# Layer 2 of a graph network laid out in order, with node blocks taken up by the group of edges that completes them

## What was changed

The ends of the first 13 blocks are given in groups instead of iterations, each the same or earlier than before (112 to 107, 152 to 151, 184 to 184, 216 to 212 and so on to 384 to 379). Layer 2 gets what layers 0, 1 and 3 had: 384 groups unrolled, with narrower windows and the parts of 13 blocks between groups; only the last iteration and the last block stay in the general loop. GpSimd takes the indices of these groups from the resident list `idx_src` and not from small buffers that SyncE fills. The tests on `linear` (every layer but 2) fall away. The last iteration of layer 2 now issues four gathers for its padding group too, instead of one.

```diff
-BLOCK_ENDS = (14, 19, 23, 27, 30, 33, 35, 38, 40, 42, 44, 46, 48, 49)
+BLOCK_ENDS = (107, 151, 184, 212, 237, 259, 279, 298, 316, 333, 349, 364, 379)
...
-    NIT = ITERS - 1 - FIRST if linear else 0
+    NIT = ITERS - 1 - FIRST
     NG = NIT * PER
-    STEPS = NG if layer == 0 else PIECES * len(PANELS) if dense else 0
+    STEPS = PIECES * len(PANELS) if dense else NG
...
-        if layer == 0:
-            first_step[b] = (BLOCK_ENDS[b] - FIRST) * PER
+        if not dense:
+            first_step[b] = BLOCK_ENDS[b] - FIRST * PER
         else:
             ready = 0
             if b <= 7:
-                ends = min(BLOCK_ENDS[b] * PER, DENSE_1)
+                ends = min(BLOCK_ENDS[b], DENSE_1)
                 ready = PIECES * (2 + min(k for k, panel in enumerate(PANELS) if panel[0] + panel[1] >= ends))
-            if BLOCK_ENDS[b] * PER > DENSE_1:
+            if BLOCK_ENDS[b] > DENSE_1:
...
 # GpSimd
-                if mlp:
-                    with pool.Fori(0, load_passes(pool)) as p:
-                        with pool.Fori(0, ITERS - 1) as i:
-                            for g in range(PER):
-                                gather(p * ITERS + i, g)
                         for g in range(PER):
-                            gather(p * ITERS + (ITERS - 1), g, padding=(ITERS * PER - PER + g) * GE >= E)
-                else:
...
+                for q in range(NG):
+                    gather_group(q)
+                last = load_last(pool)
+                with pool.Fori(0, load_passes(pool)) as p:
+                    with pool.Fori(0, last) as i:
                         for g in range(PER):
+                            gather_slot(NIT + p * ITERS + i, p * ITERS + i, g)
...
 # SyncE, layer 2
+                    for q in range(NG):
+                        if q % PER == 0:
+                            bases = load_ordered(SP_ENGINE, q)
+                        load_attr_group(q)
+                        load_rcv_group(q, bases[q % PER])
...
 # ScalarE, layer 2
+                    for q in range(LAST_STEP):
+                        if q in part_at:
+                            node_part(*part_at[q])
+                        if q + 2 < NG:
+                            copy_flipped((q + 2) // PER, (q + 2) % PER, span_of(q + 2))
+                        if q < NG:
+                            relu(q // PER, q % PER)
+                        if q + 2 < NG:
+                            widen((q + 2) % PER, span_of(q + 2))
...
 # VectorE, layer 2
+                    for q in range(LAST_STEP):
...
+                            add_sender(q // PER, q % PER)
+                        if q + 3 < NG:
+                            select_group(q + 3)
+                        if 0 < q <= NG:
+                            add_sums((q - 1) // PER, (q - 1) % PER, bases[(q - 1) % PER], span_of(q - 1))
...
+                        if q in part_at:
+                            if part_at[q][0] == 0:
+                                dve.wait_ge(acc_added, min(q, NG) + 2)
+                            node_part(*part_at[q])
...
-                if linear:
-                    dve.wait_ge(acc_added, NG + 2)
...
+                dve.wait_ge(acc_added, NG + 2)
+                nc.vector.tensor_copy(window_iota, iota[:, :]).then_inc(shifted, 1)
+                dve.wait_ge(shifted, 2)
+                dve.wait_ge(stored, 16 * stores * (static_blocks + 1))
+                if mlp:
...
+                    for g in range(3):
+                        select(NIT, first, g)
...
 # TensorE, layer 2
+                    for q in range(LAST_STEP):
+                        if q in part_at:
+                            node_part(*part_at[q])
+                        if q + 2 < NG:
+                            flip_group(q + 2)
+                        if q + 1 < NG:
+                            hidden_group(q + 1)
+                        if q < NG:
+                            sum_up(q // PER, q % PER, span_of(q))
```

More of the change, by code:

```diff
@@ L389, in _ @@
                 link(nc.vector.tensor_scalar(double[:, :], group_of[:, :], float(DOUBLE_1), None, ALU.is_lt))
-                count_from(lowest, BLOCK_ENDS[0] * PER, 1.0)
-                for end in BLOCK_ENDS[1:NB - 1]:
-                    count_from(lowest, end * PER)
+                count_from(lowest, BLOCK_ENDS[0], 1.0)
+                for end in BLOCK_ENDS[1:]:
+                    count_from(lowest, end)
                 link(nc.vector.tensor_scalar(lowest[:, :], lowest[:, :], float(BLK), None, ALU.mult))
@@ L836, in layer_phase @@
     final = layer == 3
-    linear = not mlp
     dense = layer in (1, 3)
@@ L868, in layer_phase @@
     first_step = {}
-    for b in range(NB - 1 if linear else 0):
-        if layer == 0:
-            first_step[b] = (BLOCK_ENDS[b] - FIRST) * PER
+    for b in range(NB - 1):
+        if not dense:
+            first_step[b] = BLOCK_ENDS[b] - FIRST * PER
         else:
@@ L874, in layer_phase @@
             if b <= 7:
-                ends = min(BLOCK_ENDS[b] * PER, DENSE_1)
+                ends = min(BLOCK_ENDS[b], DENSE_1)
                 ready = PIECES * (2 + min(k for k, panel in enumerate(PANELS) if panel[0] + panel[1] >= ends))
-            if BLOCK_ENDS[b] * PER > DENSE_1:
+            if BLOCK_ENDS[b] > DENSE_1:
                 ready = max(ready, 1 + min(z for z in range(STEPS)
-                                           if DENSE_1 + groups_by[z] >= BLOCK_ENDS[b] * PER))
+                                           if DENSE_1 + groups_by[z] >= BLOCK_ENDS[b]))
             first_step[b] = ready
@@ L887, in layer_phase @@
     static_blocks = len(first_step)
-    LAST_STEP = max(list(part_at) + [STEPS + PIECES - 1]) + 1 if linear else 0
+    LAST_STEP = max(list(part_at) + [STEPS + PIECES - 1]) + 1
     idx_in = [sem(name + f"idx_in{g}") for g in range(PER)]
@@ L1073, in load_bases, with load_ordered @@
                     for v in values]
-        def load_ordered(group):
+        def load_ordered(engine_type, group):
             _, values = nc.values_load_multi_w_load_instructions(
-                env["ordered_row"][0:1, bass.ds(group, PER)], engines=[DVE_ENGINE], min_val=0, max_val=NPAD,
+                env["ordered_row"][0:1, bass.ds(group, PER)], engines=[engine_type], min_val=0, max_val=NPAD,
                 skip_runtime_bounds_check_because="the table holds nodes, or the spare columns behind them")
@@ L1084, in run @@
             n_passes = load_passes(eng)
[L1085 to L1088, removed]
+            last_block = load_last_block(eng)
+            first = load_first(eng)
+            first_block = load_first_block(eng)
+            schedule = control["schedule"]
             with eng.Fori(0, n_passes) as p:
@@ L1108, in _ @@
                 of = table[0] if mlp else table
[L1110 to L1120, removed]
                 def gather_group(q):
@@ L1141, in gather_slot @@
                         ).then_inc(gathered[g], 16)
-                if mlp:
-                    with pool.Fori(0, load_passes(pool)) as p:
-                        with pool.Fori(0, ITERS - 1) as i:
-                            for g in range(PER):
-                                gather(p * ITERS + i, g)
-                        for g in range(PER):
-                            gather(p * ITERS + (ITERS - 1), g, padding=(ITERS * PER - PER + g) * GE >= E)
-                else:
[L1151 to L1157, removed]
+                for q in range(NG):
[3 more added lines that the diff above has]
+                    with pool.Fori(0, last) as i:
+                        for g in range(PER):
+                            gather_slot(NIT + p * ITERS + i, p * ITERS + i, g)
             @block.sync
@@ L1206, in load_attr_group @@
                     j = g % SLOTS
-                    sp.wait_ge(attr_ready, q + 1)
+                    sp.wait_ge(flipped if mlp else attr_ready, q + 1)
                     if group == full:
@@ L1213, in load_attr_group, with load_rcv_group @@
                         sp.dma_start(attr[j][:, :], groups[min(group, full - 1)]).then_inc(attr_in[g], 16)
+                def load_rcv_group(q, base):
+                    span = span_of(q)
+                    sp.wait_ge(pre_ready, q + 1)
+                    sp.dma_start(rcv[q % SLOTS][0:span, :], table[1][bass.ds(base, span), :]
+                                 ).then_inc(rcv_in[q % PER], 16)
                 def store_frames(k):
@@ L1235, in _ @@
                         load_piece(s)
-                first = sp.snap(load_first(sp)) if linear else 0
+                first = sp.snap(load_first(sp))
                 for g in range(PER):
@@ L1252, in _ @@
                 if mlp:
-                    bases = load_bases(SP_ENGINE, 0, 0, SLOTS)
+                    for q in range(NG):
[3 more added lines that the diff above has]
+                        load_rcv_group(q, bases[q % PER])
+                    bases = load_bases(SP_ENGINE, 0, first * PER, SLOTS)
                     for g in range(SLOTS):
```

(92 more changed lines are left out.)

## The program it belongs to

```python
h = jnp.maximum(_layernorm(x, axis=-1), 0.0)          # ahead of each layer
# layer 0: messages by edge type
xproj = jnp.einsum('ni,rio->rno', h, weight)
x = x + segment_sum(xproj[etype, src], dst) + h_bias + h @ loop_weight
# layer 1: plain sum of senders
x = x + concatenate([h, segment_sum(h[src], dst)], axis=1) @ W.T + b
# layer 2: a small network on every edge
e = relu(concatenate([h[src], h[dst], edge_attr], axis=-1) @ W1 + b1)
m = segment_sum(e @ W2 + b2, dst) / maximum(degree, 1.0)[:, None]
x = x + m + (h @ Wn + bn)
# layer 3: linear in the sender and the edge
msg = concatenate([h[src], edge_attr], axis=1) @ W1 + b1
x = x + concatenate([h, segment_sum(msg, dst)], axis=1) @ W2 + b2
```

## Baseline

| what | value |
|---|---|
| time, median of 3 | 5,726.98 us (5,721.9 to 5,728.95) |
| profiled execution | 5,733.04 us, span 5,731.2 us |
| GpSimd (POOL) busy | 4,014.2 us, 70% |
| TensorE (PE) busy | 4,210.6 us, 73% |
| VectorE (DVE) busy | 2,432.6 us, 42% |
| ScalarE (ACT) busy | 2,072.7 us, 36% |
| mean granted TensorE clock | 0.839 of full speed |

### One profiled run, no edit

The page is one execution under the profiler, slowest core; times in us unless marked ns, Lnnn a source line. Parts: engine busy times, 40 slices in busy tenths (PEclk is TensorE's granted clock), DMA queues, the critical chain, the costliest instruction groups (busy, mean ns, idle before and its releaser), DMA issues. The chain is left out here.

```text
span 5731.2 us, 86379 instructions
## 1 busy us (share of the span) xinstructions
PE 4210.6 (73%) x24800; PEld 2675.3 (47%) x24815; DVE 2432.6 (42%) x6392; ACT 2072.7 (36%) x3761; POOL 4014.2 (70%) x4125
## 2 busy tenths in 40 slices
PE   5766667667777777689975666667777677768996
PEld 3343444443333333335554555555556555643444
DVE  6654444444444454344543223333333333334442
ACT  4533434444457777001112333334334334410000
POOL 0377777777777777577753777777777777757775
PEclk8866667777777788799986999999998989979997
DMA  5643333333344444567742333333333333356773
GB/s 179 245 82 77 81 80 89 86 91 87 89 109 132 125 139 136 181 234 254 264 142 55 79 80 79 82 79 82 83 82 85 82 83 83 85 178 230 264 268 96
DMA packets 626790, 724.54 MB, mean 126 GB/s; under 512 B 235557, under 2 KB 526858, under 8 KB 607084
## 3 DMA queue, kind: packets, MB, share of 16 engines
q1 hardware_dynamic: 427578, 506.86, 26.9%
q0 software_dynamic: 130976, 185.66, 15.5%
q10 hardware_dynamic: 67986, 28.96, 1.9%
HBM read 518.59 MB, written 201.58 MB: 126 GB/s over the span
## 5 line engine op out<-in xcount | busy, mean ns | idle before, releaser
L1128 POOL DMA_INDIRECT layer_msg<-rel_table,idx_rel x1536 | 1569.3, 1022 | 487.8 <-issue 464.2
L1117 POOL DMA_INDIRECT layer_msg<-snd_table,layer_idx x1565 | 1483.5, 948 | 607.4 <-issue 473.3
L1811 PE MATMUL layer_sum_ps<-layer_sel,layer_msg 128*128 128x128 f32 (+14 forms) x8192 | 983.2, 268 | 920.8 <-DVE layer_hidden_acc L1531 386.6
L1811 PEld LDWEIGHTS layer_sum_ps<-layer_sel,layer_msg 128*97 128x97 f32 (+2 forms) x8192 | 892.5, 184 | 1148.9 <-issue 1076.4
L1348 ACT CAST layer_frames<-layer_unit_ps 128x700 fp8e4<-128x700 f32 (+9 forms) x1268 | 940.4, 785 | 1003.1 <-PE layer_unit_ps L1835 901.2
L1835 PE MATMUL layer_unit_ps<-layer_frame_hot,layer_low_hot 128*128 128x350 bf16 (+9 forms) x3792 | 1030.9, 419 | 142.6 <-ACT layer_frames L1348 128.4
L1128 POOL DMA_INDIRECT layer_msg<-h_table,idx_src x896 | 851.4, 950 | 348.9 <-issue 264.4
L1851 PE MATMUL layer_panel_ps<-layer_piece,layer_pairs 128*128 128x504 fp8e4 (+9 forms) x3920 | 882.3, 382 | 38.4 <-DMA layer_piece<-counts 38.4
L1522 DVE TENSOR_TENSOR layer_msg<-layer_pre_ps,layer_msg 128x512 f32<-128x512 f32 x392 | 271.1, 691 | 1031.2 <-DMA layer_msg<-snd_table,layer_idx 871.4
L1835 PEld LDWEIGHTS layer_unit_ps<-layer_frame_hot,layer_low_hot 128*128 128x128 bf16 x3792 | 402.1, 124 | 619.2 <-ACT layer_frames L1348 302.9
L1851 PEld LDWEIGHTS layer_panel_ps<-layer_piece,layer_pairs 128*128 128x128 f16 x3920 | 376.0, 98 | 478.4 <-issue 71.8
(11 more groups left out here) (236 smaller groups left out, 3588.1 us busy)
## 6 DMA issues: line engine op xcount, KB each, us to landing
layer_piece<-counts SPq DMA_DIRECT2D x48, 1575.0 KB
layer_attr<-in_edge_attr_dram SPq DMA_DIRECT2D x790, 64.0 KB
rel_table<-first_rows SPq DMA_DIRECT2D x98, 512.0 KB, 2.7
layer_piece<-counts SPq DMA_DIRECT2D x24, 1500.0 KB
layer_piece<-counts SPq DMA_DIRECT2D x16, 1593.8 KB
layer_rcv<-rcv_table SPq DMA_DIRECT2D x396, 64.0 KB
layer_msg<-snd_table,layer_idx POOLq DMA_INDIRECT x1565
layer_piece<-counts SPq DMA_DIRECT2D x16, 1543.8 KB
```

Source lines behind the costliest of these rows:

```text
L1117: nc.gpsimd.indirect_dma_start(msg[g][:, u, 0:2 * D if dense else width], None, of, bass.IndirectOffsetOnAxis(ap=idx_slot[g][:, u:u + 1], ...
L1128: nc.gpsimd.indirect_dma_start(msg[g][:, u, 0:2 * D if dense else width], None, of, bass.IndirectOffsetOnAxis(ap=idx[:, at:at + 1], axis=0 ...
L1811: last = nc.tensor.matmul(sum_ps[g % 2][0:sums, 0:span], msg[g][:, u, c0:c1], sel[j][:, u, 0:span], start=n_part == 0, stop=n_part == len( ...
```

## A guess before measuring

GpSimd's gathers were taken to set the pace in layer 2; savings of 10 (layer 3), 11 (layer 1), 4 (layer 0) and 1 us (layer 2) summed to 26 us off, giving 5,701 us, between 5,687 and 5,717.

## On the chip

New time over old: 1.0386, so slower.

The changed kernel took 5,951.43 us (median of 9 runs, 5,926.36 to 6,019.34), the kernel before 5,724.67 us on the same chips (10 runs). The ratio is 1.0386, with a 95% interval of 1.0368 to 1.0404: slower by 227 us, where 26 us less were forecast. The ratio is taken without the longest run, 6,019.34 us, which was over 1.5% above the fastest. The profiled execution took 5,968.82 us, with a span of 5,966.9 us.

What follows compares the result with a forecast made beforehand.

Steps and rivals of the forecast that it cites:

- The step that failed: Layer 2: narrower selections, copies and sums fall on engines that wait for gathers anyway; about nothing from its 2,000 us.
- The way to slower that the prediction named: Layer 2: unrolled stream makes each gather 1,022 ns instead of 948, 114 us, about 5,815 us; chance of slower 0.07.
- The terms that did come: Ends of layers 0, 1 and 3: late blocks begin three to five steps earlier; 4, 11 and 10 us off.
- the 4 us forecast: Gap after layer 0's last gather: block 12 runs among the last five groups, about 4 us off the 37.85.
- The 1 us from layer 2's own end: Layer 2's end: saving nearly given back by three more gathers (1.25 us each) and a drain; 1 us off.

## Afterwards

### Why the prediction was wrong

**The cause.** The changed kernel is slower because layer 2's matmuls, cut from 128 receivers to windows of 8 to 80, no longer held TensorE at its upper clock level. In the first thousand microseconds of the layer the granted clock was 0.50 of full speed (1.2 instead of 2.4 GHz) where the kernel before had 0.91 to 0.99 over stretches of 300 us; a group then cost TensorE 6.4 us instead of 3.3, more than the 5.0 us that its four gathers take on GpSimd, and TensorE became what the layer waits for. Layer 2 grew by 260 us, while the other layers gained 26. With all of layer 2's windows made wide again and the rest of the change kept, the kernel took 5,703.28 us, 0.9968 of the time before. With the windows left narrow and four matmuls a group added whose result nobody reads, it took 5,729.15 us (one run) instead of 5,951.43: with more work on TensorE, and nothing else changed, the clock from 3,300 to 3,600 us was 0.99 again and nearly all of the loss was gone.

**The step that failed** is the one that put the narrower work of layer 2 at about nothing, because it falls on engines that wait for gathers anyway. That GpSimd's gathers set the pace before was right, and so was that VectorE and ScalarE would be freed (by 150 and 147 us). But that TensorE waits anyway was taken from a profile at the upper clock. It worked 3.3 us of every 5.0, at 0.99; at 0.50 even the narrowed matmuls took 6.4 us. The slack was there only as long as the upper level was granted, and the change took away the work under which it had been.

**Why nothing was won in return.** Narrowing a matmul hardly shortens it here. These are groups of TensorE's instructions by form while the changed kernel had a granted clock of 1.00 (4,120 to 4,190 us; busy, mean ns, idle):

```profile
L1810 PE MATMUL layer_pre_ps<-layer_rcv,layer_sel_t 40*128 40x128 f32 x104 | 15.0, 285 | 0.0
L1827 PE MATMUL layer_sum_ps<-layer_sel,layer_msg 128*128 128x40 f32 x90 | 12.4, 285 | 0.0
```

In the kernel before, the sums' matmuls with 128 columns took 285 ns as well, and those of the hidden layer with 128 rows 277 ns (3,300 to 3,600 us):

```profile
L1811 PE MATMUL layer_sum_ps<-layer_sel,layer_msg 128*128 128x128 f32 x480 | 68.1, 285 | 103.1 <-DVE layer_hidden_acc L1531 89.3 <-ACT layer_msg L1328 13.8
L1794 PE MATMUL layer_pre_ps<-layer_rcv,layer_sel_t 128*128 128x128 f32 x480 | 64.1, 277 | 0.0
```

Even with 16 columns a matmul of the sums took 265 ns at 0.99, in the kernel with four more matmuls a group. At 0.50, in the changed kernel from 3,300 to 3,600 us, the narrow ones took more than either:

```profile
L1810 PE MATMUL layer_pre_ps<-layer_rcv,layer_sel_t 16*128 16x128 f32 x320 | 82.9, 436 | 0.0
L1827 PE MATMUL layer_sum_ps<-layer_sel,layer_msg 128*128 128x16 f32 x328 | 77.4, 377 | 0.0
```

The loads of these matmuls' weights did not shrink with fewer rows either: at 0.50 a load with 16 rows took 323 ns and one with 128 rows 327:

```profile
L1827 PEld LDWEIGHTS layer_sum_ps<-layer_sel,layer_msg 128*128 128x128 f32 x368 | 81.9, 327 | 10.3 <-issue 10.3
L1810 PEld LDWEIGHTS layer_pre_ps<-layer_rcv,layer_sel_t 16*128 16x128 f32 x320 | 71.1, 323 | 60.2 <-issue 60.2
```

The Trainium skill says so in "TensorE: Matmul & The Clock Gate", section "LDWEIGHTS (loading the stationary operand)": a load's time goes by its columns, and one of 32 rows takes as long as one of 128. This trace agrees, with 323 against 327 ns.

**The way to slower that the prediction named** was not the one taken. It let each gather of layer 2 become as slow as those of layer 0, 1,022 ns; they stayed at 948.

**The terms that did come.** That earlier block ends would shorten the ends of layers 0, 1 and 3 was right: 4, 11 and 10 us were forecast, 8.6, 7.0 and 10.0 measured, each in one profiled execution. That these sum to the 25 forecast is in part luck. In the four further kernels, whose layers 0, 1 and 3 are the same, the savings were 13.6 to 22.7, 5.2 to 6.8 and 7.5 to 10.1 us: layer 0 took 2,093.4 to 2,102.5 us there and 2,107.5 in the changed kernel, with gathers of 1,013 to 1,021 ns. What the end of layer 0 gave is steadier: the gap between its last gather and layer 1's first fell from 37.85 to 29.87 us, and to 29.5 to 29.7 in the other four, twice the 4 us forecast. In layer 1 the gap behind the last gather fell by 17.9 us (130.77 to 112.84), but that gather came 10.9 us later in its layer: its gathers waited 19.8 us in all for TensorE's sums, where they had waited 8.9 (2,300 to 2,970 us). So some of what left the tail came back as waits within the layer. The 1 us from layer 2's own end was of the wrong sign even with the clock kept: with wide windows layer 2 took 7.1 us more than before. Three gathers more (3.75 us) and a gather of 952 instead of 948 ns (1,536 times 4 ns, 6.1 us) cost 9.9, and the gap behind the layer gave back 2.8 (32.05 to 29.27). So the 5,701 us forecast lies near the time of the change without the narrow windows, 5,703.28 us, but by luck in part: the gain was 17 us and not 26, from a kernel before that took 5,720.16 us there and not the 5,726.98 that the forecast started from, and its terms partly cancel.

**What stays open.** With the sums alone made wide again the kernel took 5,701.33 us, at a granted clock of 0.76 from 3,300 to 3,600 us; with the hidden layer and the transposes alone, 5,713.55 us at 0.79 (one run each). Why both narrow gives 0.50 and either wide a clock in between was not taken apart further. Whether all of the narrowing could be kept for the wider windows late in the layer was not tried.

### What to carry to other kernels

Before taking work off TensorE because it waits for something else, work out what its time per step would be at half the clock; where that is above the pace of the bottleneck, the work that looks wasteful may be what keeps the engine fast enough. Look at what a cut saves, too: a float32 matmul with 40 columns took as long here as one with 128, so the cut could win next to nothing on TensorE and was worth making, if at all, only on VectorE, ScalarE and the transfers. A slack read from a profile holds at the clock of that profile; beside a busy share, read the granted clock of the same stretch.

### What the runs showed of the hardware

A TensorE that the profile counts as busy without gaps can stay at its lower level. The changed kernel's windows in 10 us steps, around a stay at the upper level that began while a node block was taken up, show both levels with back-to-back work:

```profile
4080.00:4090.00 10.00, 10.00 (x34) 6.47 (x33) 1.08 (x3) 3.73 (x9) 6.44 (x7) 0.50 0.19 48
...
4110.00:4120.00 10.00, 10.00 (x60) 7.10 (x58) 2.45 (x5) 3.19 (x9) 7.27 (x8) 0.83 0.43 108
4120.00:4130.00 10.00, 10.00 (x66) 6.97 (x66) 2.88 (x9) 4.35 (x12) 7.54 (x8) 1.00 0.30 77
...
4190.00:4200.00 10.00, 8.94 (x60) 6.46 (x61) 2.05 (x6) 3.32 (x10) 7.55 (x8) 0.99 0.29 78
4200.00:4210.00 10.00, 10.00 (x34) 6.53 (x33) 2.06 (x6) 2.94 (x8) 7.54 (x8) 0.50 0.23 61
```

From 4,040 to 4,100 us TensorE was busy 10.00 of every 10 us, at 0.50. At 1.00 it then made up its arrears, busy 70.00 us of the 70 from 4,120 to 4,190 us. When it next had to wait (8.94 of 10 us), the lower level came back, and there it was again without a pause. That the wait brought the fall is not shown. In the kernel with four more matmuls a group, the granted clock from 3,250 to 3,300 us was 0.80, both levels within 50 us, with TensorE busy 50.00 of 50; and the kernel before kept 0.99 with TensorE busy only 196.52 us of 300. (Busy time counts a matmul's record to its modelled end; it is no measure of how much of the array works.)

The Trainium skill, in "TensorE: Matmul & The Clock Gate", section "Part 1: The HAM clock gate", lets the level follow how busy TensorE has recently been and asks for no idle gaps. The two levels are seen here; but by the profile's busy time the rule does not hold in this case, since 300.00 us of 300 went with 0.50 after the change and 196.52 us of 300 with 0.99 before it, and the measurement decides. What the chip itself counts as busy no run here shows.
